# One instruction over two banks for product copies and root additions in a graph network

## What was changed

The copy of a message product from PSUM to SBUF reads both banks of `ps_w` in one VectorE instruction, where it was one for each bank. The additions of the root products do the same, two instructions a group in place of four. TensorE signals a product once, behind its last matmul, and the semaphore values that others wait for are changed to match.

```diff
 def product(g):
...
                     if g >= 1:
-                        t.wait_ge(m_kept, 2 * g)
+                        t.wait_ge(m_kept, g)
                     for q in range(H):
                         at = nc.tensor.matmul(ps_w[:, q * 4 * D:(q + 1) * 4 * D], ...)
-                        if q % 2 == 1:
-                            at.then_inc(made, 1)
+                    at.then_inc(made, 1)
...
 def add_root(g):
...
-                    for h in range(2):
-                        j = slice(h * H, (h + 1) * H)
-                        nc.vector.tensor_tensor(yt[:, j, :], v[:, j, 0:D], yt[:, j, :], ALU.add).then_inc(root_read, 1)
-                        nc.vector.tensor_tensor(zt[:, j, :], v[:, j, D:2 * D], zt[:, j, :], ALU.add).then_inc(root_read, 1)
+                    nc.vector.tensor_tensor(yt, v[:, :, 0:D], yt, ALU.add).then_inc(root_read, 1)
+                    nc.vector.tensor_tensor(zt, v[:, :, D:2 * D], zt, ALU.add).then_inc(root_read, 1)
...
 def keep_products(g):
...
-                    for h in range(2):
-                        dve.wait_ge(made, 2 * g + h + 1)
-                        nc.vector.tensor_copy(m[:, g % 3, h * 512:(h + 1) * 512], ps_w[:, h * 512:(h + 1) * 512]).then_inc(m_kept, 1)
+                    dve.wait_ge(made, g + 1)
+                    nc.vector.tensor_copy(m[:, g % 3, :], ps_w[:, :]).then_inc(m_kept, 1)
```

More of the change, by code:

```diff
@@ L905, in root @@
                     if g >= 2:
-                        t.wait_ge(root_read, 4 * g - 4)
+                        t.wait_ge(root_read, 2 * g - 2)
                     for q in range(H):
@@ L915, in turn @@
                     else:
-                        t.wait_ge(root_read, 4 * G)
+                        t.wait_ge(root_read, 2 * G)
                     for q in range(H):
@@ L972, in keep_turned @@
                     if g >= 3:
-                        dve.wait_ge(made, g - 2 if last else 2 * g - 4)
+                        dve.wait_ge(made, g - 2)
                         if not last:
@@ L1039, in store_z @@
                 def store_z(g):
-                    sp.wait_ge(root_read, 4 * g + 4)
+                    sp.wait_ge(root_read, 2 * g + 2)
                     sp.dma_start(rows(y_tab, g), y[:, g % AHEAD, :]).then_inc(y_stored[g % AHEAD], 16)
@@ L1056, in store_products @@
                 def store_products(g):
-                    sp.wait_ge(m_kept, 2 * g + 2)
+                    sp.wait_ge(m_kept, g + 1)
                     sp.dma_start(rows(next_m, g), m[:, g % 3, :]).then_inc(m_stored[g % 3], 16)
```

## The program it belongs to

```python
for l in range(N_LAYERS):
    m1 = (h @ lin1_w[l].T)[src]
    out1 = _seg_mean(m1, dst, n)
    m2 = (h @ lin2_w[l].T)[dst]
    out2 = _seg_mean(m2, src, n)
    h = jax.nn.relu(h @ root_w[l].T + root_b[l] + out1 + out2)
    xs.append(h)
cat = jnp.concatenate(xs, axis=-1)
return cat @ final_w.T + final_b
```

## Where the time went without the edit

| | us |
|---|---|
| median of 3 runs (3783.04 to 3799.58) | 3794.57 |
| the profiled execution, its own time | 3794.96 |
| its span in the profile | 3793.0 |
| TensorE busy (matmul) | 3050.7 (80%) |
| VectorE busy | 2354.4 (62%) |
| GpSimd busy | 1833.9 (48%) |
| ScalarE busy | 1173.2 (31%) |
| L983, copies of products, 200 of 128x512 | 133.7 |
| L935, message products, 800 matmuls | 206.7 |

### Its profile

One profiled execution on the slowest core, in us unless ns is written; L12 is line 12 of the kernel. 1 busy time (PEld: TensorE's weight loads), 2 busy tenths in 40 slices (PEclk: granted clock), 3 DMA queues, 4 the chain that ended last, 5 costly groups with the idle time before them and its releaser, 6 DMA issues. The chain is left out here.

```text
span 3793.0 us, 56822 instructions
## 1 busy us (share of the span) xinstructions
PE 3050.7 (80%) x14641; PEld 2272.2 (60%) x14641; DVE 2354.4 (62%) x4934; ACT 1173.2 (31%) x3754; POOL 1833.9 (48%) x1771
## 2 busy tenths in 40 slices
PE   6660332688888998978839999998999997999988
PEld 1120000355554443346629889887989886988987
DVE  9880996555553334678834664873564685466476
ACT  0000220122222223447714444332444332444433
POOL 1000775688800000047737777606777732777760
PEclk9775555566565558978855995995896798599598
DMA  0000444222204443569922972852693574298275
GB/s 18 19 19 20 132 141 145 28 46 46 49 32 141 140 132 98 139 187 321 322 80 66 302 256 71 268 214 85 200 305 120 180 254 177 57 302 273 66 214 161
DMA packets 318026, 552.41 MB, mean 146 GB/s; under 512 B 89149, under 2 KB 89467, under 8 KB 317675
## 3 DMA queue, kind: packets, MB, share of 16 engines
q1 hardware_dynamic: 228203, 471.37, 37.7%
q0 software_dynamic: 78400, 52.30, 7.4%
q10 hardware_dynamic: 11200, 25.91, 2.6%
HBM read 267.80 MB, written 281.55 MB: 145 GB/s over the span
## 5 line engine op out<-in xcount | busy, mean ns | idle before, releaser
L778 POOL DMA_INDIRECT layer_msg<-m_tab,kept_other x1176 | 1119.9, 952 | 653.8 <-issue 308.6
L753 PE MATMUL layer_ps_ring<-layer_msg,layer_oh 128*128 x7140 | 1116.1, 329 | 104.6 <-issue 52.0
L753 PEld LDWEIGHTS layer_ps_ring<-layer_msg,layer_oh 128*128 128x128 f32 x7140 | 1095.5, 244 | 163.5 <-issue 158.9
L731 DVE TENSOR_TENSOR layer_oh<-layer_ps_lanes,kept_match 128x1024 f32<-128x1024 f32 x450 | 550.2, 1224 | 673.1 <-PE layer_ps_ring L753 672.4
L763 ACT ACTIVATE layer_mean<-layer_ps_ring,kept_inv 128x64 f32<-128x64 f32 x2400 | 523.3, 329 | 1165.8 <-PE layer_ps_ring L753 1161.4
L337 POOL DMA_INDIRECT sorted<-early_pay,early_spot x196 | 204.9, 1045 | 663.1 <-POOLq L93 603.6
L337 POOL DMA_INDIRECT sorted<-attr_attr,early_spot x196 | 193.4, 987 | 430.5 <-POOLq L93 371.1
L778 POOL DMA_INDIRECT msg_own<-h_tab,early_other x196 | 304.3, 1552 | 105.9 <-issue 58.9
L753 PE MATMUL edges_ps_ring<-msg_own,edges_oh 128*128 x1190 | 234.2, 382 | 83.2 <-DVE edges_oh L731 34.6
L753 PEld LDWEIGHTS edges_ps_ring<-msg_own,edges_oh 128*128 128x128 f32 x1190 | 223.9, 291 | 101.8 <-issue 101.8
L763 ACT ACTIVATE edges_mean<-edges_ps_ring,kept_inv 128x64 f32<-128x64 f32 x400 | 87.2, 329 | 428.9 <-PE edges_ps_ring L753 428.9
(11 more groups left out here) (252 smaller groups left out, 4126.6 us busy)
## 6 DMA issues: line engine op xcount, KB each, us to landing
layer_y<-y_tab SPq DMA_DIRECT2D x200, 256.0 KB, 4.6
m_tab<-layer_m SPq DMA_DIRECT2D x100, 512.0 KB
layer_turned_in<-t_tab SPq DMA_DIRECT2D x150, 256.0 KB, 4.4
y_tab<-layer_y SPq DMA_DIRECT2D x150, 256.0 KB, 3.0
z_tab<-layer_mean SPq DMA_DIRECT2D x150, 256.0 KB, 3.8
layer_z<-z_tab SPq DMA_DIRECT2D x150, 256.0 KB
m_tab<-fin_m SPq DMA_DIRECT2D x50, 512.0 KB, 4.0
t_tab<-layer_rows_t SPq DMA_DIRECT2D x100, 256.0 KB, 2.9
```

Source lines behind the costliest of these rows:

```text
L731: self.nc.vector.tensor_tensor(self.oh[:, at % 3], self.lanes[:, 0:P].unsqueeze(1).to_broadcast([P, 8, P]), self.k.match[:, d, 8 * n:8 * n ...
L753: add = self.nc.tensor.matmul(self.ring[:, bass.ds(place, D)], self.oh[:, hot % 3, q, :], msg[:, bass.ds(chunk, D)], start=False, stop=Tru ...
L778: self.nc.gpsimd.indirect_dma_start(out=to(q), out_offset=None, in_=table, in_offset=bass.IndirectOffsetOnAxis(ap=index(q), axis=0), **({" ...
```

## Expected

The prediction took TensorE to bound the message network's three layers, so VectorE's savings counted nothing and added latency made the sum 0 to +3 us. It forecast 3795 us, between 3780 and 3808.

## Timing with the edit

Change in run time: +1.3%.

The changed kernel takes 3840.46 us (median of 4, 3832.91 to 3841.81) against 3791.15 us before (median of 4, 3783.04 to 3799.58). The ratio is 1.0126, with a 95% interval of 1.0098 to 1.0153. By the ratio it is slower by about 48 us, where no difference was forecast. The profiled execution of after is the shortest of its four; its span is 3830.9 us, 37.9 more than the 3793.0 of before.

The account below looks back on a forecast made before the run.

Parts of the forecast that it names:

- VectorE gets shorter work, worth nothing as it is not the bound: Message network's three layers: merged copies and additions shorten VectorE's work, but TensorE does not wait for it, so no gain.
- as estimated (11): Message product copies on VectorE: one copy saves 0.1 us a group, 11 us over 100 groups.
- the bound of 45: Root product additions on VectorE: two in place of four save at most 0.3 us a group, 45 us over 150.
- The copy ends 0.5 us later: Message product copy: it must wait for the product's end, finishing near 2444.7 in place of 2444.16.
- 0.7 us of slack: Between the later copy's end and TensorE's next product, starting at 2445.44: some 0.7 us stays.
- only the end of two layers shows the delay, 1 us: End of the two layers that store products: the copy's delay is bare there, 2 x 0.5 = 1 us.
- the sum: Whole kernel: the change's effects together add 0 to +3 us.
- The way to the slow side: Later copy pushes the turned rows and through them every full-clock product: 100 x 0.5 = 50 us, kernel at 3845 us.
- the 9% that slower was given: Whole kernel: chance of 0.09 for slower, beside 0.81 for within 0.5% and 0.10 for faster by over 0.5%.

## Looking back

### Why the prediction was wrong

The forecast was 3795 us, unchanged, and the kernel took 3840.46. **The main cause:** the single copy of a message product must wait for the whole product, where the first of two copies could start after its first half, and this delay reaches TensorE by way of a register load. With that wait alone put into the kernel before, and both copies left as they were, it took 3852.24 us against 3792.82. The delay of 0.6 us goes through VectorE's fixed order (copy, means, turned rows) to the turned rows. TensorE's turn (four transposes of finished rows) waits for rows kept before, and behind that wait stands a load into registers, 1.6 to 3.2 us long, that the next matmuls of the ring (the sums of gathered messages) need for their addresses. It starts 0.16 us after the rows are kept, so it starts 0.6 us later too. TensorE stood idle 29.8 us more in the second passes of the first two layers, and ran the same matmuls 15.1 us longer at a lower granted clock. With this load moved ahead of the turn, and the copy as late as ever, the changed kernel took 3725.43 us.

Point by point:

- *VectorE gets shorter work, worth nothing as it is not the bound.* Right. The copies fell from 133.7 to 122.4 us as estimated (11), and the additions saved 17 us, within the bound of 45. With the merged additions alone the kernel took 3787.37 us, ratio 0.9989 (0.9977 to 1.0002).
- *The copy ends 0.5 us later.* Right in kind and nearly in size. VectorE keeps the turned rows 1.20 us ahead of TensorE's turn in place of 1.81, so 0.6 us.
- *The next product starts late enough that 0.7 us of slack stays, and only the end of two layers shows the delay, 1 us.* This is the step that failed. The slack was measured to the next product's matmuls, and there it held: TensorE's recorded wait for the copy went from 4.6 us to 7.3. The delay did its harm one link further, at the register load, which the views of busy work leave out and the view by source line shows: before, the ring's matmuls already stood idle behind it in 18 of 42 steps, 0.40 us in the median and most often with "issue" as the reason, so the slack of the load was spent. A later step in VectorE's order was not followed to its reader, and the repeated gap with no releaser has no place in the sum.
- *The way to the slow side: the later copy pushes the turned rows and through them every product, 100 x 0.5 us, 3845 us.* Its time was nearly met (3840.46), by coincidence, and its first half is what happened. Its second half is not: it is not the products that come late but the ring of every second step, by 0.9 us more (median gap of 1.32 in place of 0.40), and the lower clock adds its share. It should have had far more than the 9% that slower was given.

The Trainium skill, Perfetto Trace Analysis, section Sequencer Loop, says that a sequencer pushes engine instructions into a queue, while a control instruction is executed by the sequencer itself when it comes to it. The trace agrees: in one step of after the load began at 2396.38, 1.04 us before the first matmul of the turn (2397.42), which stands ahead of it in the stream, and 0.16 us after the rows were kept, as the wait for them stands ahead of it as an instruction of its own. With the load moved ahead of that wait the gap, 1.32 us in the median, is gone. How many matmuls the stream can be ahead of the array no run here shows. Nor is it known why the loads ahead of the gaps took 2.53 us in the median of after and 2.16 with the wait alone.

The lower clock came with the gaps. In the changed kernel with the load moved, which has no gaps, the two passes had a mean granted clock of 0.99; before it was 0.96 and 0.98, after 0.95 and 0.93. That the idle time makes the clock fall fits all these kernels, but it was not tested alone.

### What to carry to other kernels

Merging two instructions into one also merges their waits. Where the first could run during its producer's work, the merged one moves everything that stands behind it in its engine's order, so follow the delay to each semaphore that is signalled later in that step and on to who waits for it. The Trainium skill puts the other side of this, in Perfetto Trace Analysis, section Optimizing Scalar/DVE Operations: when VectorE isn't saturated but causes bubbles on others, "breaking up instructions may allow work to be completed sooner"; here VectorE was 62% busy, and two copies beat one by about 50 us. A small gap that recurs ahead of the same matmuls, with no releaser, was here a path with no slack left: look in the instruction stream for a register load behind a wait, read its times in the trace by its source line, and put the load ahead of the wait.

### What the runs showed of the hardware

- The 450 loads of 16 or 18 words into TensorE's registers in the three layers of the kernel before took 1.11 to 2.96 us, 1.61 in the median, and they are not in the busy time. Behind a wait that cleared late such a load cost, with what stands around it, up to 2.0 us of idle TensorE. Ahead of the wait it cost nothing that is seen, and moving it took some 60 us off the kernel before (ratio 0.9816).
- A load stood still behind a wait that was an instruction of its own (it began 0.16 us after the signal), but it did not stay behind the queued matmuls: it began about 1 us before the turn's four, which precede it in the stream.
- One VectorE instruction over two banks of PSUM costs what its elements cost: 1.22 us for a copy of 1,024 elements, where two of 512 run 1.33 us, and 0.68 us for an addition of 512, where two of 256 take 0.41 each and overlap a little.
